# Expert gates spread through a DRAM scratch instead of through TensorE

**Trace summary.** How to read it: one execution, slowest core, us unless ns; L and a number is a source line. 1 busy time by engine, 2 the same in 40 slices (tenths; PEclk the granted TensorE clock), 3 DMA queues, 4 the chain that set the end, 5 groups by cost and what they waited for, 6 DMA issues and landing times.

```text
span 226.1 us, 3966 instructions
## 1 busy us (share of the span) xinstructions
PE 204.1 (90%) x1122; PEld 127.6 (56%) x1122; DVE 153.3 (68%) x705; ACT 152.0 (67%) x270; POOL 91.9 (41%) x99
## 2 busy tenths in 40 slices
PE   0699999899989999999999999989989999998941
PEld 0486777587667566565665474656556545536411
DVE  1345668864888587899398778978696885756221
ACT  1240548554575898789887987895996797874720
POOL 8403074560715414714661563441455156124041
PEclk9985799785785999999999999997999999997995
DMA  5447120000000000010001001001000100100101
GB/s 117 111 130 168 41 84 1 3 1 0 0 4 0 1 0 0 4 23 1 0 4 23 0 3 23 1 1 26 0 1 0 23 3 0 26 0 3 23 0 23
DMA packets 13525, 4.95 MB, mean 22 GB/s; under 512 B 11264, under 2 KB 12480, under 8 KB 13504
## 3 DMA queue, kind: packets, MB, share of 16 engines
q1 hardware_dynamic: 12560, 4.63, 8.9%
q10 hardware_dynamic: 944, 0.07, 0.3%
HBM read 3.67 MB, written 1.03 MB: 21 GB/s over the span
## 4 chain that ended last, share of the span: by engine, by line
PE 85%; DVE 5%; ACT 3%; issue 2%; ACTq 2%; POOL 2%; POOLq 1%; DVEq 0%
PE bank L1280 13%; PE bank L1120 13%; PE bank L1121 9%; PE bank L1162 5%; PE bank L1163 4%; PE bank L1167 4%; PE bank L1211 4%; PE bank L1286 4%; PE bank L1115 4%; PE bank L1292 2%; PE bank L1236 2%; PE bank L1217 2%; PE bank L1250 2%; PE bank L1224 2%; DVE yg L879 2%
## 5 line engine op out<-in xcount | busy, mean ns | idle before, releaser
L579 ACT ACTIVATE eg<-bank,eb 128x504 f32<-128x504 f32 x64 | 42.4, 676 | 11.0 <-PE bank L1121 10.7
L1280 PE MATMUL bank<-eg,ew 128*64 128x504 f32 x128 | 34.2, 613 | 0.4 <-ACT y_ev L597 0.4
L879 DVE TENSOR_TENSOR yg<-y_ev,bank 128x504 f32<-128x504 f32 x32 | 21.6, 675 | 16.1 <-ACT y_ev L597 9.1
L1120 PE MATMUL bank<-z3T,ew_hi 128*128 128x504 f32 x64 | 30.4, 476 | 0.0
L410 POOL TENSOR_TENSOR a_rs<-a_var,minus_half 126x8 f32<-126x8 f32 x8 | 14.7, 1841 | 35.3 <-DVE a_var L960 35.3
L1121 PE MATMUL bank<-z3T,ew_lo 128*128 128x504 f32 x64 | 26.4, 413 | 0.0
L597 ACT ACTIVATE y_ev<-bank,eb 128x504 f32<-128x504 f32 x32 | 21.7, 678 | 7.0 <-PE bank L1280 6.5
L1162 PE MATMUL bank<-x_hi,wc_hi 128*128 128x508 f32 x32 | 16.1, 503 | 7.8 <-DVE x_lo L732 7.8
L399 POOL TENSOR_TENSOR b_rs<-b_var,minus_half 126x4 f32<-126x4 f32 x8 | 9.0, 1122 | 28.4 <-DVE b_var L897 28.4
L437 POOL TENSOR_TENSOR sum<-yg 128x504 f32<-128x504 f32 x8 | 10.3, 1284 | 19.9 <-DVE yg L879 10.6
L1120 PEld LDWEIGHTS bank<-z3T,ew_hi 128*128 128x128 f32 x64 | 13.0, 203 | 9.3 <-issue 6.4
(11 more groups left out here) (192 smaller groups left out, 497.1 us busy)
## 6 DMA issues: line engine op xcount, KB each, us to landing
x_sb<-in_x SPq DMA_DIRECT2D x8, 256.0 KB, 3.1
out<-o_sb SPq DMA_DIRECT2D x8, 126.0 KB
ew_raw<-in_L_ffn_W SPq DMA_DIRECT2D x2, 256.0 KB, 3.7
wk_sb<-in_L_tok_W_k SPq DMA_DIRECT2D x1, 256.0 KB, 3.5
ew<-in_L_ffn_W SPq DMA_DIRECT2D x1, 256.0 KB, 3.2
wxT<-in_L_attn_Wx SPq DMA_DIRECT2D x2, 64.0 KB, 3.1
w_raw<-in_L_attn_W SPq DMA_DIRECT2D x2, 64.0 KB, 3.0
g_col<-in_L_attn_ln_g SPq DMA_DIRECT2D x4, 0.2 KB, 2.8
```

The lines of the kernel that those rows point to most:

```text
L579: act.activation(eg[e % 4][:], cols(BH[e % 2]), ACT.Gelu, bias=eb1[:, e:e + 1]).then_inc(gelu[e], 1)
L879: dve.tensor_tensor(yg[j][:], y_ev[j % 2][:], cols(BW), ALU.mult).then_inc(gated[j], 1)
L1120: pe.matmul(dst, w_hi, data, start=True, stop=False)
L1280: ins = pe.matmul(BY[s * C:(s + 1) * C, 0:NT], ew2[:, 2 * j + s, :], eg[(2 * j + s) % 4][:], start=True, stop=True)
```

**Starting point.**

- time, median of 3 runs: 226.0 us (225.53 to 227.25)
- profiled execution: its time, its span: 227.8 us, 226.1 us
- TensorE busy: 204.1 us (90%)
- VectorE busy: 153.3 us (68%)
- ScalarE busy: 152.0 us (67%)
- GpSimd busy: 91.9 us (41%)
- chain that ended last: TensorE 85%, VectorE 5%, ScalarE 3%
- DMA over the span: 4.95 MB, mean 22 GB/s
- busy of 40 us, from 100 to 140 us: TensorE 39.9, VectorE 31.3, ScalarE 34.0

**Computes.**

```python
logits = jnp.einsum('bsd,de->bse', xn, Wr) + br
top_vals, top_idx = jax.lax.top_k(logits, K)            # K = 2, E = 8
w = jax.nn.softmax(top_vals, axis=-1)
w_full = jnp.einsum('bsk,bske->bse', w, jax.nn.one_hot(top_idx, E, dtype=w.dtype))
for e in range(E):
    h = jax.nn.gelu(jnp.einsum('bsd,dh->bsh', xn, W1[e]) + b1[e], approximate=False)
    y_e = jnp.einsum('bsh,hd->bsd', h, W2[e]) + b2[e]
    y = y + y_e * w_full[..., e, None]
```

**Change tried.** The gates are written by VectorE in the order expert, chunk (`w` is now [P, NE, CH]). SyncE sends them to a DRAM scratch `gate_rows` [8, 8, 504], and then loads them back with a broadcast, so that each of 128 partitions holds its expert's gate of all four pairs (`gates_all`, 128 x 4 x 504, two buffers). The two waits for landing are semaphores. The transpose, its copy and the spreading matmuls are gone, and so are the gates' high and low parts and `sel`. Bank BW becomes a second bank for the pairs' outputs; VectorE reads them from PSUM, adds the bias and multiplies in one instruction, in place of ScalarE's eviction and VectorE's product. The logits go to bank BM instead of BW. The call lists of all engines are set anew; of each an extract is shown.

```diff
@@ sync
+            def gates_to_rows(b):
+                sp.wait_ge(S["w"], b + 1)
+                sp.dma_start(gate_rows[b].rearrange("e (c p) -> p (e c)", p=P),
+                             at(w, b)[:].rearrange("p e c -> p (e c)"),
+                             allow_slow_non_contiguous=True).then_inc(at(gates_out, b), 16)
+
+            def rows_to_all(b):
+                sp.wait_ge(at(gates_out, b), 16 * (b // len(w)) + 16)
+                freed(sp, gated[NP - 1], b, gates_all)
+                for s in range(2):
+                    sp.dma_start(at(gates_all, b)[s * C:(s + 1) * C, :, :],
+                                 gate_rows[b].rearrange("(j s) n -> s j n", s=2)[s].unsqueeze(0)
+                                 .to_broadcast([C, NP, NT])).then_inc(at(gates_in, b), 16)
...
+            load(4); load(5); load(6); load(7); gates_to_rows(0); rows_to_all(0); gates_to_rows(1); rows_to_all(1)
...
+            rows_to_all(6); gates_to_rows(7); rows_to_all(7); store(5); store(6); store(7)
@@ scalar
-            def copy_wT(b):
-                act.wait_ge(S["ps_w"], b + 1)
-                freed(act, ps_wb[NP - 1], b, wT)
-                act.activation(at(wT, b)[0:2 * NE, :], BW[0:2 * NE, 0:NT], ACT.Copy).then_inc(S["wT"], 1)
...
-            def outputs(b, j):
-                act.wait_ge(ps_y[j], b + 1)
-                if b == 0 and j == 0:
-                    act.wait_ge(ffn_w_in, FFN_DMAS)
-                if j < 2:
-                    freed(act, gated[j + 2], b)
-                else:
-                    act.wait_ge(gated[j - 2], b + 1)
-                act.activation(y_ev[j % 2][:], cols(BY), ACT.Identity, bias=eb2[:, j:j + 1]).then_inc(yev[j], 1)
@@ vector
             def gates(b):
                 dve.wait_ge(S["hot_p"], b + 1)
-                dve.tensor_tensor(at(w, b)[:], at(hot_p, b)[:, :, 0, :], at(hot_p, b)[:, :, 1, :], ALU.add).then_inc(S["w"], 1)
+                if b >= len(w):
+                    dve.wait_ge(at(gates_out, b), 16 * (b // len(w)))
+                dve.tensor_tensor(at(w, b)[:].rearrange("p e c -> p c e"), at(hot_p, b)[:, :, 0, :], at(hot_p, b)[:, :, 1, :], ALU.add).then_inc(S["w"], 1)
...
             def gate(b, j):
-                dve.wait_ge(yev[j], b + 1)
-                dve.wait_ge(ps_wb[j], b + 1)
+                dve.wait_ge(ps_y[j], b + 1)
+                dve.wait_ge(at(gates_in, b), 32 * (b // len(gates_all)) + 32)
+                if b == 0:
+                    dve.wait_ge(ffn_w_in, FFN_DMAS)
                 if j < 2:
                     freed(dve, S["sum0"], b)
-                dve.tensor_tensor(yg[j][:], y_ev[j % 2][:], cols(BW), ALU.mult).then_inc(gated[j], 1)
+                else:
+                    freed(dve, S["sum1"], b)
+                dve.scalar_tensor_tensor(out=yg[j][:], in0=cols(BYS[j % 2]), scalar=eb2[:, j:j + 1],
+                                         in1=at(gates_all, b)[:, j, :], op0=ALU.add, op1=ALU.mult).then_inc(gated[j], 1)
...
+            gate(5, 3); logits(6); top_two(6); top_places(6); one_hot(6); gate_pair(6); place_gates(6); gates(6)
+            gate(5, 2); result_half(5); result(5); mlp_residual_half(7); mlp_residual(7); m_stats(7)
+            m_mean_variance(7); m_center(7); m_normed(7); z3_low(7); gate(6, 0); logits(7); top_two(7)
+            top_places(7); one_hot(7); gate_pair(7); place_gates(7); gates(7); gate(6, 1); gate(6, 2); gate(6, 3)
+            result_half(6); result(6); gate(7, 1); gate(7, 0); gate(7, 3); gate(7, 2); result_half(7); result(7)
@@ tensor
             def outputs(b, j):
                 pe.wait_ge(gelu[2 * j + 1], b + 1)
                 if b == 0:
                     pe.wait_ge(ffn_w_in, FFN_DMAS)
-                if j:
-                    pe.wait_ge(yev[j - 1], b + 1)
+                if j >= 2:
+                    pe.wait_ge(gated[j - 2], b + 1)
+                elif j:
+                    freed(pe, gated[NP - 1], b)
                 else:
                     freed(pe, S["o"], b)
                 for s in range(2):
-                    ins = pe.matmul(BY[s * C:(s + 1) * C, 0:NT], ew2[:, 2 * j + s, :], eg[(2 * j + s) % 4][:],
+                    ins = pe.matmul(BYS[j % 2][s * C:(s + 1) * C, 0:NT], ew2[:, 2 * j + s, :], eg[(2 * j + s) % 4][:],
                                     start=True, stop=True)
                 ins.then_inc(ps_y[j], 1)
 
-            def spread_gates(b, j):
-                pe.wait_ge(gated[j - 1] if j else S["wT"], b + 1)
-                pe.matmul(cols(BW), sel[:, j, :], at(wT, b)[:], start=True, stop=True).then_inc(ps_wb[j], 1)
...
+            turn_z3(7); route(7); outputs(6, 2); hidden(7, 0); outputs(6, 3); hidden(7, 1); hidden(7, 2)
+            hidden(7, 3); turn_result(6); hidden(7, 4); hidden(7, 5); outputs(7, 0); outputs(7, 1); hidden(7, 6)
+            hidden(7, 7); outputs(7, 3); outputs(7, 2); turn_result(7)
```

More of the change, by code:

```diff
@@ L187, in audio_tower_kernel @@
         hot_p = ring("hot_p", 2, [P, CH, 2, NE])
-        w = ring("w", 2, [P, CH, NE])
-        whl = ring("whl", 2, [P, CH, 2, NE], F32R)
-        wT = ring("wT", 2, [128, NT], F32R)
+        w = ring("w", 2, [P, NE, CH])
+        gates_all = ring("gates_all", 2, [128, NP, NT])
         eg = [sb(f"eg{k}", [EH, NT]) for k in range(4)]
-        y_ev = [sb(f"y_ev{k}", [128, NT]) for k in range(2)]
         yg = [sb(f"yg{k}", [128, NT]) for k in range(NP)]
@@ L216, in audio_tower_kernel @@
         ps_y = [sem(f"ps_y{j}") for j in range(NP)]
-        ps_wb = [sem(f"ps_wb{j}") for j in range(NP)]
-        yev = [sem(f"yev{j}") for j in range(NP)]
+        gates_out = [sem(f"gates_out{k}") for k in range(len(w))]
+        gates_in = [sem(f"gates_in{k}") for k in range(len(gates_all))]
         gated = [sem(f"gated{j}") for j in range(NP)]
@@ L329, in _ @@
             ffn_loads()
-            load(4); load(5); load(6); load(7); store(0); store(1); store(2); store(3); store(4); store(5); store(6)
-            store(7)
+            load(4); load(5); load(6); load(7); gates_to_rows(0); rows_to_all(0); gates_to_rows(1); rows_to_all(1)
+            gates_to_rows(2); rows_to_all(2); gates_to_rows(3); store(0); rows_to_all(3); store(1); gates_to_rows(4)
+            rows_to_all(4); store(2); store(3); gates_to_rows(5); rows_to_all(5); store(4); gates_to_rows(6)
+            rows_to_all(6); gates_to_rows(7); rows_to_all(7); store(5); store(6); store(7)
             for k in range(len(out_stored)):
@@ L599, in _ @@
[L599 to L623, removed]
@@ L629, in _ @@
[L629 to L633 removed]
+            x_high(0); x_high(1); copy_late_taps(0); tokens(0); mlp_weights(); x_high(2); z_high(0)
@@ new lines, in _ @@
+            mlp_out(0); tokens(5); key_exp(2); query_exp(2); x_high(7); z3_high(0); copy_late_taps(6); z2_high(1)
+            copy_z3T(0); hidden(0, 0); copy_qT(2); copy_z2T(1); gate_tanh(0); hidden(0, 1); mlp_hidden(1, 0)
+            hidden(0, 2); copy_zT(3); mlp_hidden(1, 1); hidden(0, 3); key_query_logits(3); z_high(4); mlp_out(1)
+            query_exp(3); key_exp(3); hidden(0, 4); hidden(0, 5); z3_high(1); hidden(0, 6); hidden(0, 7); z2_high(2)
+            copy_z3T(1); copy_qT(3); tokens(6); copy_z2T(2); z_high(5); hidden(1, 0); gate_tanh(1); copy_zT(4)
@@ new lines, in _ @@
+            mlp_hidden(2, 0); hidden(1, 1); hidden(1, 2); mlp_hidden(2, 1); hidden(1, 3); key_query_logits(4)
+            mlp_out(2); key_exp(4); query_exp(4); hidden(1, 4); z2_high(3); hidden(1, 5); z3_high(2); hidden(1, 6)
+            copy_z3T(2); hidden(1, 7); copy_qT(4); gate_tanh(2); copy_late_taps(7); copy_z2T(3); copy_zT(5)
+            tokens(7); mlp_hidden(3, 0); hidden(2, 0); mlp_hidden(3, 1); hidden(2, 1); hidden(2, 2); mlp_out(3)
+            hidden(2, 3); key_query_logits(5); hidden(2, 4); z_high(6); hidden(2, 5); z3_high(3); hidden(2, 6)
@@ new lines, in _ @@
+            hidden(2, 7); z2_high(4); copy_z3T(3); key_exp(5); query_exp(5); copy_z2T(4); gate_tanh(3)
+            mlp_hidden(4, 0); hidden(3, 0); mlp_hidden(4, 1); copy_qT(5); hidden(3, 1); mlp_out(4); hidden(3, 2)
+            hidden(3, 3); copy_zT(6); z_high(7); hidden(3, 4); hidden(3, 5); key_query_logits(6); z3_high(4)
+            hidden(3, 6); hidden(3, 7); copy_z3T(4); key_exp(6); z2_high(5); query_exp(6); hidden(4, 0); copy_z2T(5)
+            gate_tanh(4); hidden(4, 1); mlp_hidden(5, 0); hidden(4, 2); mlp_hidden(5, 1); mlp_out(5); hidden(4, 3)
@@ new lines, in _ @@
+            copy_qT(6); hidden(4, 4); hidden(4, 5); copy_zT(7); z3_high(5); hidden(4, 6); key_query_logits(7)
+            copy_z3T(5); hidden(4, 7); z2_high(6); key_exp(7); gate_tanh(5); query_exp(7); copy_z2T(6)
+            mlp_hidden(6, 0); hidden(5, 0); mlp_hidden(6, 1); hidden(5, 1); mlp_out(6); hidden(5, 2); hidden(5, 3)
+            copy_qT(7); hidden(5, 4); hidden(5, 5); z3_high(6); hidden(5, 6); hidden(5, 7); copy_z3T(6); z2_high(7)
+            copy_z2T(7); gate_tanh(6); hidden(6, 0); mlp_hidden(7, 0); hidden(6, 1); mlp_hidden(7, 1); hidden(6, 2)
@@ L636, in _ @@
```

(125 more changed lines are left out.)

174 lines of the change are left out of this document (54 added, 120 removed).

**Estimate beforehand.** TensorE was taken to bound the kernel wherever it has work for several batches. From 226.0 us, 14.5 of the 16.6 us removed came off, 3 and 4.7 us of exposed round trip were added: 219 us, range 209 to 236.

**Outcome.** Run time went up by 22.2%.

The kernel takes 276.9 us with the change (275.5 to 278.6) and 226.6 us without it in the same comparison: ratio 1.222, 95% interval 1.213 to 1.232. It is slower by 50 us, far outside the range that was given.

The account below looks back on a forecast made before the run.

Parts of the forecast that it names:

- the size of the write: Gates' write to DRAM scratch, 4032 packets of 4 bytes: taken as 3.5 us, from small loads of 2.6 and 2.8 us.
- forecast 12.4: Round trip of a batch's gates through memory: write 3.5 us plus two loads 8.9 us, 12.4 us.
- forecast 15.8: Gates to gates in the last two batches: at least 12.4 + 0.7 + 2.7 = 15.8 us, against 12.7; 3 us lost.
- forecast 23.3: Behind the last gates: 12.4 us trip plus 10.9 us remaining work, 23.3 us against 18.6; 4.7 us lost.
- The loads: Two loads of the gates from scratch, 1.03 MB: 2.8 us plus 6.1 us at 168 GB/s, 8.9 us.
- The loop: VectorE's order: batch b's gate product precedes batch b+1's logits, so gates to gates takes at least 15.8 us.
- The strongest case against: Costly 4-byte packets or half-rate loads: trip about 17 us, 20 us loop binds every batch, about 240 us; slower outcomes 0.31.
- the sum: Whole kernel: 226.0 - 14.5 (TensorE work removed) + 3 (last gates-to-gates turn) + 4.7 (behind last gates) = 219.2 us.

**Why the prediction was wrong.**

**Main cause.** Writing each batch's gates to DRAM as 4032 separate 4-byte pieces takes 11.0 us, and a round trip of 18.7 us in the median (17.7 to 20.2) then sets the pace. With the same 16 KB in 126 pieces of 128 bytes, and waits, loads and order unchanged, the write takes 1.4 us and the kernel 216.7 us instead of 276.9: the form of the write costs 60 us, more than the whole loss of 50 us.

**The step that failed: the size of the write.** The prediction took 3.5 us for it, from a load of 1024 small packets that landed in 2.6 us, no later than a load of 0.2 KB (2.8 us). It measured 11.0 us. The load was no bad guide for its own number of pieces, since a write of 1008 took 2.9 us from its issue to the issue of the loads; the step from there to 4032 was what failed. It was taken to cost 0.9 us and cost 8.1. Two loads of 2.6 and 2.8 us gave no price per piece, and the trace before has no write of that many. So the doubt belonged in the range, and the range ended at 236 us. With 8-byte pieces the mechanism shows at the size that it was priced for: trips of 12.1 to 12.9 us (forecast 12.4), 15.1 us from batch 6's gates to batch 7's (forecast 15.8), 25.2 us behind the last gates (forecast 23.3), and 220.7 us in all (forecast 219). The Trainium skill, "DMA: Bandwidth & Descriptors", section "Rules for kernel authors", says that a non-contiguous last dimension becomes one descriptor per element and advises to rearrange it. The trace agrees: the packets on SyncE's queue fall by 8 x 2016 when a piece holds two gates instead of one. With 4, 8, 16 and 128 bytes in a piece the same bytes take 11.0, 4.9, 2.9 and 1.4 us.

**The loads were sized well,** a little too high. 8.9 us were forecast; from their issue to the first product it is 7.2 to 7.9 us. With the short write they cost nothing that can be seen: 216.7 us with them, 217.3 us with neither transfers nor waits.

**The loop was named, and its floor taken for its length.** The prediction said that a product of batch b stands before the logits of b+1 on VectorE, so gates to gates takes at least the trip and 3.4 us. So it came in the last turn: 18.9 us of trip, then 3.0 us to the next gates, 21.9 us. But it was charged for the last two batches only, and the other turns were taken to be hidden. The seven turns took 21.9 to 28.8 us, 24.7 in the mean, against 18.6 us before (the prediction put today's turns at 17 to 18): 42 of the 50 us lie here. In such turns TensorE stood at the output matmuls, whose bank is freed by the product, five times and for 29.0 us in all, with the next route and attention work behind them in its list. With the next gates moved ahead of the products the time fell only from 276.9 to 264.6 us, so VectorE's order was a small part of it; that TensorE's order makes up the rest was not shown by a run. Behind the last gates 12.7 us were lost (31.5 against 18.8) instead of the 4.7 forecast; the last trip was 6.1 us longer than its forecast.

**The strongest case against was the right one, and too mild.** It had the mechanism (expensive small packets, a loop that binds in every batch) with a trip of 17 us and a time of 240 us, and got 0.31 for all slower outcomes. The trip was 18.7 us, but the time 37 us higher. Two things that it did not have are on record; how the 37 us divide between them and the rest was not measured. First, TensorE's clock: its waits of 5 to 7 us were followed by stretches at half clock. Between the gates of the first and the last batch it was busy for 129.2 us at a mean granted clock of 0.82; with 8, 16 or 128 bytes in a piece the same 647 or 648 instructions took 114.4, 115.4 and 112.6 us there, at 0.97 to 1.00. Second, result stores share the queue with the small packets: when nobody waited for the gates but the transfers went on, the kernel took 225.1 us, with 7.9 us of waiting for stores, and 217.3 us without the transfers (one run).

**The gain was real, but smaller than the sum had it.** The matmuls and transposes taken off TensorE were put at 16.6 us. The transposes are 32 and took 3.5 us, not 2, so 18.1 us would have been right. From the last gates on 4.7 us were to be lost. With 16-byte pieces the profiled span is 216.7 us against 226.1: 5.4 us earlier at batch 0's gates, 7.7 us won to batch 7's, and 3.7 us lost behind them (22.5 against 18.8 us). The middle part goes with the removed work: TensorE's busy time fell there from 126.2 to 115.4 us, at nearly the same clock (0.98 and 0.97). The first part does not: ahead of batch 0's gates it ran nearly as many instructions before and after (372 and 371), and took 67.1 us at a granted clock of 0.80 before and 62.3 us at 0.86 after; why is open. So the nearness of 217.1 and 220.7 us to the forecast of 219 us, with writes of 2.9 and 4.9 us, is in part luck.

**What to carry to other kernels.**

Count the contiguous pieces of a transfer, not its bytes, before it is put between two engines; where the layout that the reader needs makes the pieces single elements, look for another layout first. The scattered write cost 9.6 us over a contiguous one, while a batch's four gate transposes took TensorE 0.44 us in the kernel before. A transpose followed by a contiguous write was not run. When a latency enters a loop of in-order engines, price it in every turn, find the engine whose next work stands behind the wait, and add what the wait does to TensorE's clock. Price a new kind of transfer only from the same kind (direction and piece size); without one, the range has to hold the bad case.

**What the runs showed of the hardware.**

A 16 KB write from SBUF to DRAM took 1.4 us in 126 pieces, from its issue to the issue of the loads that wait for it, and each piece more cost 1.7 to 1.9 ns up to 2016 pieces and 3.0 ns from there to 4032, all DMA engines together. Count and size were changed together, so the dearer last step may belong to the 4 bytes. While the 4-byte pieces went out the DMA engines showed a mean share of only 0.56 and moved 2 GB/s (72.2 to 82.7 us). Nearly half of their time is not marked busy, and yet the store issued behind the write of batch 3 came with a longer write, 12.7 us instead of 11.0. So here a share of 0.56 did not mean room for more.

TensorE lost its clock in such waits. Timeline of TensorE in the kernel after, and the windows row that follows the wait (granted clock 0.50, that is 1.2 GHz of 2.4):

```profile
209.84 0.51 PE L1091 MATMUL bank<-ident_r,z3hl 126*128 126x126 f32 x4 [0.29 <-ACT eg L576]
215.65 1.95 PE L1251 MATMUL bank<-eg,ew 128*64 128x504 f32 x4 [5.30 <-DVE yg L856]
```

```profile
215.60:222.40 6.80, 6.75 (x22) 3.53 (x22) 4.10 (x23) 1.10 (x3) 2.04 (x2) 0.50 0.00 0
```

After 5.3 us without work the four instructions of one output pair took 1.95 us; in a stretch at full clock eight took 1.91 us. The half clock lasted through the 6.8 us shown. The Trainium skill, "TensorE: Matmul & The Clock Gate", section "HAM oscillation — how this bites in real kernels", describes a kernel whose TensorE is throttled anew at each wait for a DMA; this trace agrees, with the clock row of the page at 5 to 7 tenths again and again behind the gates' trips, and with a busy time of 206.6 us with the long waits, against 182.2 to 190.1 us for the same 1058 instructions in the five kernels in which TensorE had few or short ones (pieces of 8, 16 and 128 bytes, and the two whose product does not wait for the gates). The clock also fell without such waits: ahead of batch 0's gates its mean was 0.80 before the change and 0.86 to 0.95 after it, and there the busy time differs by 4.1 us between the kernels with 4-byte and with 128-byte pieces.

What was not tried: how a scattered load of as many 4-byte pieces behaves, whether the stores on another queue would win back their share, and a kernel with a short write that keeps the order of the tokens, which alone would show that the change can pay.
